# Gated attention as a pipeline over four groups, with one sigmoid at its end

### What is the reference?

```python
value = relu(x @ proj_v_w.T + proj_v_b)
ema_out = _multihead_damped_ema(x, ...)      # 8 lags, then relu
base = ema_out @ proj_mx_w.T + proj_mx_b
residual_weight = sigmoid(base[..., :size])
qk_gates = relu(base[..., size:size + QK + V])
intermediate = base[..., size + QK + V:]
qk, att_gate = qk_gates[..., :QK], qk_gates[..., QK:]
qkp = qk[..., None, :] * qk_weight + qk_bias
scores = einsum('bld,bmd->blm', query * scaling, key_t) + bias
attn = softmax(scores, axis=-1)
wout = einsum('blm,bmv->blv', attn, val_t)
h = relu(intermediate + wout * att_gate @ proj_h_w.T + proj_h_b)
out = res_in + residual_weight * (h - res_in)
```

### What was edited?

All four groups have buffers of their own for the input, the average, the gates, the values and the hidden result; queries, keys, scores and probabilities have two. TensorE projects up to two groups ahead, and the closing product moves from the bank of the scores to the bank of the queries, after all four projections are read. The softmax passes the negated maximum as the bias of four exponentials of 128x128, which also give the row sums. The maximum with zero of the values goes from VectorE to GpSimd, and so does the closing blend of the first three groups. ScalarE stores the residual weight's argument with the identity function, and one sigmoid over all four groups follows near the end.

```diff
--- before.py
+++ after.py
@@ -1357,106 +1357,184 @@
     wmx, wv, wh, mb = t.w["m_mx"], t.w["m_v"], t.w["m_h"], t.w["m_b"]
     with ExitStack() as ctx:
         sb = lambda n, s, d=F32: ctx.enter_context(nc.sbuf_tensor("m_" + n, s, d))
-        xg = sb("xg", [P, 2, TL, P])
...
+        xg, ema = sb("xg", [P, G, TL, P]), sb("ema", [P, G, TL, P])
+        acc, qk = sb("acc", [P, 2, TL, P]), sb("qk", [P, 2, TL, P])
+        q, k = sb("q", [P, 2, TL, P]), sb("k", [P, 2, TL, P])
+        rw, gate = sb("rw", [P, G, TL, P]), sb("gate", [P, G, 2, TL, P])
+        vt = sb("v", [P, G, TL, 256])
+        sc, pT = sb("sc", [P, 2, TL, P]), sb("pT", [P, 2, TL, P])
+        mx, sm = sb("mx", [P, 2, TL]), sb("sm", [P, 2, TL])
+        wg, hT = sb("wg", [P, 2, 2, TL, P]), sb("hT", [P, G, TL, P])
...
         cols = lambda a, n: seq(a)[:, :, n * SQ:n * SQ + SQ].rearrange("p l (i s) -> p i l s", i=TL)
         by_tile = lambda a: a.rearrange("p i (l s) -> p i l s", l=L1)
+        PIECES = (1, 2, 3, 0)
+        QUERY, SUM = ps[1], ps[1]
+
+        def blend(v, n, link):
+            link(v.tensor_tensor(hT[:, n], hT[:, n], xg[:, n], ALU.subtract))
+            link(v.tensor_tensor(hT[:, n], hT[:, n], rw[:, n], ALU.mult))
+            return v.tensor_tensor(cols(outT[:], n), by_tile(hT[:, n]), by_tile(xg[:, n]), ALU.add)
         @block.gpsimd
         def _(pool):
+            link = Chain(pool, blended)
             for n in range(G):
-                if n >= 2:
-                    pool.wait_ge(finished, n - 1)
-                nc.gpsimd.tensor_copy(by_tile(xg[:, n % 2]), cols(t.xT[:], n)).then_inc(x_ready, 1)
+                nc.gpsimd.tensor_copy(by_tile(xg[:, n]), cols(t.xT[:], n)).then_inc(x_ready, 1)
+            for n in range(G):
+                pool.wait_ge(v_added, n + 1)
+                nc.gpsimd.tensor_scalar(vt[:, n], vt[:, n], 0.0, None, ALU.max).then_inc(v_ready, 1)
+            pool.wait_ge(rw_ready, 1)
+            for n in range(G - 1):
+                pool.wait_ge(h_ready, n + 1)
+                link(blend(nc.gpsimd, n, link))
         @block.tensor
         def _(pe):
             def project(n):
-
                 pe.wait_ge(ema_ready, n + 1)
                 if n:
                     pe.wait_ge(activated, 4 * n)
-                for c in range(4):
-                    nc.tensor.matmul(ps[c][:], wmx[:, c * P:c * P + P], flat(ema[:, n % 2]), start=True, stop=True).then_inc(projected, 1)
+                for c in PIECES:
+                    nc.tensor.matmul(ps[c][:], wmx[:, c * P:c * P + P], flat(ema[:, n]), start=True, stop=True).then_inc(projected, 1)
             def values(n):
+                pe.wait_ge(x_ready, n + 1)
+                if n:
+                    pe.wait_ge(v_added, n)
+                if n == 3:
+                    pe.wait_ge(gated, 1)
+                for i in range(TL):
+                    last = nc.tensor.matmul(ps[4 + i // 2][:, 256 * (i % 2):256 * (i % 2) + 256], xg[:, n, i], wv[:],
+                                            start=True, stop=True)
+                last.then_inc(v_projected, 1)
+
+            def scores(n):
+                pe.wait_ge(qk_ready, 2 * n + 2)
+                if n:
+                    pe.wait_ge(masked, n)
+                for i in range(TL):
+                    last = nc.tensor.matmul(ps[6][:, i * P:i * P + P], q[:, n % 2, i], k[:, n % 2, i], start=True, stop=True)
+                last.then_inc(scored, 1)
+
+            def turn(n):
+                pe.wait_ge(probs, n + 1)
+                if n:
+                    pe.wait_ge(pT_ready, n)
+                for i in range(TL):
+                    last = nc.tensor.transpose(ps[7][:, i * P:i * P + P], sc[:, n % 2, i], t.ident[:])
+                last.then_inc(turned, 1)
+
+            def mix(n):
+                pe.wait_ge(v_ready, n + 1)
+                pe.wait_ge(v_added, min(n + 3, G))
                 if n:
                     pe.wait_ge(gated, n)
-                for i in range(TL):
...
                 pe.wait_ge(pT_ready, n + 1)
                 for c in range(2):
                     for i in range(TL):
-                        last = nc.tensor.matmul(ps[4 + c][:, i * P:i * P + P], vt[:, i, c * P:c * P + P], pT[:, i],
+                        last = nc.tensor.matmul(ps[4 + c][:, i * P:i * P + P], vt[:, n, i, c * P:c * P + P], pT[:, n % 2, i],
                                                 start=True, stop=True)
                 last.then_inc(mixed, 1)
-                if n + 1 < G:
-                    project(n + 1)
-                    values(n + 1)
+
+            def total(n):
+                pe.wait_ge(activated, 4 * G)
+                if n:
+                    pe.wait_ge(h_ready, n)
+                nc.tensor.matmul(SUM[:], wmx[:, 4 * P:5 * P], flat(ema[:, n]), start=True, stop=False)
                 pe.wait_ge(gated, n + 1)
-                nc.tensor.matmul(ps[6][:], wmx[:, 4 * P:5 * P], flat(ema[:, n % 2]), start=True, stop=False)
                 for c in range(2):
-                    last = nc.tensor.matmul(ps[6][:], wh[:, c], flat(wg[:, c]), start=False, stop=c == 1)
+                    last = nc.tensor.matmul(SUM[:], wh[:, c], flat(wg[:, n % 2, c]), start=False, stop=c == 1)
                 last.then_inc(summed, 1)
+
+            values(0)
+            project(0)
+            project(1)
+            values(1)
+            scores(0)
+            for n in range(2):
+                project(n + 2)
+                values(n + 2)
+                scores(n + 1)
+                turn(n)
+                if n:
+                    total(n - 1)
+                mix(n)
+            scores(3)
+            for n in range(2, G):
+                turn(n)
+                total(n - 1)
+                mix(n)
+            total(G - 1)
         @block.scalar
         def _(act):
             def average(n):
                 act.wait_ge(conv, n + 1)
-                nc.scalar.activation(flat(ema[:, n % 2]), flat(acc[:]), ACT.Relu).then_inc(ema_ready, 1)
+                nc.scalar.activation(flat(ema[:, n]), flat(acc[:, n % 2]), ACT.Relu).then_inc(ema_ready, 1)
             def activations(n):
+                if n >= 2:
+                    act.wait_ge(qk_ready, 2 * (n - 1))
+                act.wait_ge(projected, n * 4 + 1)
+                nc.scalar.activation(flat(qk[:, n % 2]), QUERY[:], ACT.Relu, bias=mb[:, 1:2]).then_inc(activated, 1)
+                for c in range(2):
+                    act.wait_ge(projected, n * 4 + 2 + c)
+                    nc.scalar.activation(flat(gate[:, n, c]), ps[2 + c][:], ACT.Relu, bias=mb[:, 2 + c:3 + c]).then_inc(activated, 1)
                 act.wait_ge(projected, n * 4 + 4)
-                nc.scalar.activation(flat(qk[:]), ps[1][:], ACT.Relu, bias=mb[:, 1:2]).then_inc(activated, 1)
...
+                nc.scalar.activation(flat(rw[:, n]), ps[0][:], ACT.Identity, bias=mb[:, 0:1]).then_inc(activated, 1)
+
+            def exponentials(n):
+                act.wait_ge(shifted, n + 1)
+                for i in range(TL):
+                    last = nc.scalar.activation(sc[:, n % 2, i], sc[:, n % 2, i], ACT.Exp, bias=mx[:, n % 2, i:i + 1],
+                                                accum_out=sm[:, n % 2, i:i + 1])
+                last.then_inc(exped, 1)
+
+            def copy_turned(n):
+                act.wait_ge(turned, n + 1)
+                if n >= 2:
+                    act.wait_ge(mixed, n - 1)
+                nc.scalar.activation(flat(pT[:, n % 2]), ps[7][:], ACT.Copy).then_inc(pT_ready, 1)
+
+            def hidden(n):
+                act.wait_ge(summed, n + 1)
+                nc.scalar.activation(flat(hT[:, n]), SUM[:], ACT.Relu, bias=t.w["m_hb"][:, 0:1]).then_inc(h_ready, 1)
             average(0)
             activations(0)
-            for n in range(G):
...
+            average(1)
+            activations(1)
+            average(2)
+            exponentials(0)
+            activations(2)
+            copy_turned(0)
+            average(3)
+            exponentials(1)
+            activations(3)
+            copy_turned(1)
+            hidden(0)
+            exponentials(2)
+            copy_turned(2)
+            hidden(1)
+            exponentials(3)
+            act.wait_ge(activated, 4 * G)
+            nc.scalar.activation(rw[:].rearrange("p n i s -> p (n i s)"), rw[:].rearrange("p n i s -> p (n i s)"),
+                                 ACT.Sigmoid).then_inc(rw_ready, 1)
+            copy_turned(3)
+            hidden(2)
+            hidden(3)
         @block.vector
         def _(dve):
@@ -1464,12 +1542,11 @@
             link = Chain(dve, chain_s)
             def running_average(n):
-
-                x, a = xg[:, n % 2], acc[:]
+                x, a = xg[:, n], acc[:, n % 2]
                 dve.wait_ge(x_ready, n + 1)
-                if n:
-                    dve.wait_ge(ema_ready, n)
-                link(v.tensor_scalar(flat(acc[:]), flat(xg[:, n % 2]), lags[:, 0:1], None, ALU.mult))
+                if n >= 2:
```

(93 more changed lines are left out.)

### Where does the old version spend its time?

The page is one execution under the profiler, slowest core; times in us unless marked ns, Lnnn a source line. Parts: engine busy times, 40 slices in busy tenths (PEclk is TensorE's granted clock), DMA queues, the critical chain, the costliest instruction groups (busy, mean ns, idle before and its releaser), DMA issues. The chain is left out here.

```text
span 1965.6 us, 60785 instructions
## 1 busy us (share of the span) xinstructions
PE 1348.8 (69%) x22862; PEld 1092.1 (56%) x22870; DVE 1125.3 (57%) x3872; ACT 651.2 (33%) x2380; POOL 748.7 (38%) x1612
## 2 busy tenths in 40 slices
PE   0899624576156315999379968888888888888442
PEld 0566413224134205999346637888888888888232
DVE  4455582695355673777657745555555555554763
ACT  4555321561123202444245622222222222222231
POOL 6333313681400334555435633333333333333211
PEclk9999856898578557999778985555555555555665
DMA  3650004304100313999100000000000000000001
GB/s 65 149 213 1 1 0 129 121 22 121 38 1 0 142 49 99 307 317 324 53 1 1 1 1 1 0 0 0 0 0 0 0 0 0 0 0 0 0 1 43
DMA packets 98709, 108.12 MB, mean 55 GB/s; under 512 B 30637, under 2 KB 76274, under 8 KB 98562
## 3 DMA queue, kind: packets, MB, share of 16 engines
q1 hardware_dynamic: 79298, 91.29, 14.7%
q0 software_dynamic: 6656, 9.55, 1.6%
q10 hardware_dynamic: 12672, 6.29, 1.2%
HBM read 83.74 MB, written 27.53 MB: 57 GB/s over the span
## 5 line engine op out<-in xcount | busy, mean ns | idle before, releaser
L2430 POOL COPY r_states<-gs_h 128x16 f32 x256 | 54.7, 214 | 380.4 <-DVE gs_h L2401 380.4
L2333 PE MATMUL gs_r<-gs_h,r_wh 128*128 128x8 bf16 x2048 | 97.7, 174 | 84.2 <-DVE gs_h L2401 84.2
L2419 POOL TENSOR_TENSOR gs_now<-gs_now 128x48 f32<-128x48 f32 x516 | 137.9, 267 | 20.2
L2361 ACT ACTIVATE gs_r<-gs_r 128x16 f32<-128x16 f32 x256 | 47.1, 184 | 276.7 <-PE gs_r L2333 276.7
L2401 DVE TENSOR_TENSOR_SCAN gs_h<-gs_weigh,gs_feed 128x48 f32<-128x48 f32 x256 | 65.9, 258 | 123.1 <-ACT gs_feed L2366 123.1
L2333 PEld LDWEIGHTS gs_r<-gs_h,r_wh 128*128 128x128 f16 x2048 | 74.8, 105 | 107.4 <-DVE gs_h L2401 107.4
L2394 DVE TENSOR_TENSOR gs_rh<-gs_r,gs_h 128x16 f32<-128x16 f32 x256 | 46.6, 182 | 150.7 <-ACT gs_r L2361 150.7
L1651 POOL DMA_INDIRECT expert_rows<-e_yb,e_xb x96 | 95.6, 996 | 95.6 <-DVE e_yb L1786 94.7
L2333 PE MATMUL gs_c<-gs_rleft,r_wh 128*128 128x8 bf16 x3072 | 118.0, 168 | 0.0
L2333 PE MATMUL gs_r<-gs_hleft,r_wh 128*128 128x8 bf16 x3072 | 118.0, 168 | 0.0
L2333 PE MATMUL gs_z<-gs_hleft,r_wh 128*128 128x8 bf16 x3072 | 117.8, 168 | 0.0
(11 more groups left out here) (549 smaller groups left out, 3695.8 us busy)
## 6 DMA issues: line engine op xcount, KB each, us to landing
f_w<-in_experts_W_dram SPq DMA_DIRECT2D x96, 512.0 KB, 5.1
tagged_in<-blank SPq DMA_DIRECT2D x12, 528.0 KB, 6.8
e_xb<-tagged_in SPq DMA_DIRECT2D x96, 66.0 KB, 4.7
ex_xb<-sorted_in SPq DMA_DIRECT2D x24, 256.0 KB, 5.2
sorted_out<-ex_yb ACTq DMA_DIRECT2D x16, 256.0 KB, 2.9
sorted_in<-zeros SPq DMA_DIRECT2D x6, 512.0 KB, 6.0
sorted_out<-ex_ylate ACTq DMA_DIRECT2D x8, 256.0 KB, 3.2
f_rows<-expert_rows SPq DMA_DIRECT2D x8, 256.0 KB, 5.1
```

The source lines that it names most:

```text
L2333: last = nc.tensor.matmul(bank[g][i][:, m * B:m * B + B], t.wh_parts[wpart][:, g, k, m * P:m * P + P], parts[hpart][:, k * B:k * B + B], s ...
L2361: nc.scalar.activation(r[:, i], bank[R][i][:], ACT.Sigmoid).then_inc(r_ready, 1)
L2419: g.tensor_tensor(now[k][:, slot].rearrange("p g w -> p (g w)"), full, full.bitcast(BF16)[:, 1:6 * W:2], ALU.subtract).then_inc(np_ready[k ...
L2430: g.tensor_copy(states[:, :, :, bass.ds(n, 1)].rearrange("p k b o -> p (k b o)"), h[:, (u + 1) % RH, :, 2]).then_inc(copied, 1)
```

### How long did it take before?

| | |
|---|---|
| median of three runs | 1966.52 us |
| profiled execution, its own time | 1967.43 us |
| its span | 1965.6 us |
| instructions | 60785 |
| TensorE matmul busy | 1348.8 us (69%) |
| VectorE busy | 1125.3 us (57%) |
| ScalarE busy | 651.2 us (33%) |
| GpSimd busy | 748.7 us (38%) |

### What was predicted before the run?

TensorE was to bound the steady part: fill 18, its remaining work 45, tail 4 and turns 3 us make 70 in place of 96.5. With 2 us allowed for ScalarE's order, 1966.5 - 24.5 = 1942.0 us, range 1935.5 to 1950.

### Did it help?

New time over old: 0.9837, so faster.

The changed kernel takes 1935.21 us (median of four runs, 1933.5 to 1936.29), the kernel before in the same comparison 1967.19. The ratio is 0.9837, 95% interval 0.982 to 0.9854: 32.0 us, or 1.6%, less. The prediction was 1942.0 us with a range of 1935.5 to 1950; the direction was right, the time lies just under the range, and the forecast saving was 7.5 us too small.

A forecast was written before the change was run, and what follows sets the result against it.

The forecast's parts named there:

- the overlap: In the stage, four groups that ran almost one after the other would take 70 us in place of 96.5.
- the saving passes whole to the end: Behind the stage: what follows depends on it only by its end, so all 24.5 us should come off 1966.5.
- TensorE's work per group: In the stage: 14.1 us a group, unchanged, 56.4 in all; 11 done early, 45 left nearly back to back.
- turns: In the stage: 3 us of turns that wait for an exponential or a reciprocal.
- ScalarE's order: Third and fourth exponentials behind an earlier group's closing activation, long sigmoid ahead of the last probabilities' copy: 2 us allowed.
- the last gating: At the end of the stage: a gating of 1.3 us, counted in the closing 4 us.
- The fill: Start of the stage: average 4.5 us, first projection 6.4, second projection, values and first scores about 7: 18 us.
- the steady part: Part of the stage where TensorE becomes the bound, with 45 us of its work nearly back to back.
- VectorE's load: In the stage: softmax subtraction and sum, maximum and most of the blend leave VectorE, 13.8 to about 9.7 us a group.
- the tail: End of the stage: gating 1.3 us, hidden 0.7, blend 2.1, together 4 us.
- five table loads of 1.28 us: On ScalarE in the stage: five of seven table loads go, while twelve short exponentials come.
- slower case: Fixed orders stall all engines and GpSimd's slow blends hold back the end: over 26 us of waits, about 1970 us; chance 0.02.

### Why was the prediction right in its direction and short in its size?

**The main cause.** The stage, from the first lag product to the last blend, fell from 96.50 to 66.65 us because the four groups overlap: with buffers for all groups and the new orders, each engine may start on the next group while others finish the last. With the new order and buffers but all of the old work, the stage took 66.20 us and the kernel 1936.2 us (ratio 0.9842), as good as the whole change with 1935.21 (0.9837). With the old order and the new softmax and maximum, the stage took 92.96 us and the kernel 1962.83 (0.9982). Which of the buffers and orders are needed for it was not tried one by one. The prediction had named the overlap, and that the saving passes whole to the end: 29.85 of the 31.5 us between the profiled spans lie in the stage. Both held.

A smaller part is TensorE's clock (the granted clock, as a share of full speed). With extra products that kept TensorE busy in the old order, the stage had a granted clock of 0.94 in place of 0.78 and took 91.96 us, 4.54 less. The new order with the old work ran at 0.94 too and took 66.20, so 25.8 of its 30.3 us remain at the same granted clock. Up to 2.8 us of them may still be clock, as the first projection took 6.46 us in the run with the extra products and 3.70 with the new order.

**The step that failed: TensorE's work per group.** The prediction took 14.1 us of TensorE a group, read at a granted clock of 0.84 of the kernel before, as a fixed amount, 56.4 in all. It counted 11 us of that as done by the end of the first scores and set the other 45 us for the rest, nearly back to back. In the trace TensorE is busy for only 35.3 us from the end of the first scores (557.6) to the end of the last closing product (600.4). Of the 10 us in between, 7.3 are work that became shorter, 49.1 us in the whole stage in place of 56.4, and 2.8 were done earlier, 13.8 us by the end of the first scores in place of 11. Waits on that way were 7.5 us; the prediction had 3 us for turns, 2 for ScalarE's order and 1.3 for the last gating. From the end of the first scores to the last closing product the prediction thus had 51.3 us, the trace 42.8. The overlap came as foreseen; the term that was mis-sized is TensorE's work, 45 us where 35.3 were measured.

Those 14.1 us contained the slow clock: 4 transposes in 1.12 us and a mixing in 3.78, at a granted clock of 0.50, after 5.3 us of idling. In the new order the same mixing takes about 2.0 us, at 1.00, and TensorE's busy time in the stage went from 58.87 to 49.13 us for the same 200 records. With the extra products in the old order the mixing fell to 2.05 us, so the idle time is what costs the clock. The new order is not free of it: the fourth projection, after 3.3 us of idling, took 5.40 us, the third 3.60.

**The fill.** Predicted 18 us to the end of the first scores, measured 16.9. The prediction kept the first projection at 6.4 us; it took 3.70, since the values' products had run just ahead of it and were slow in its place, in a wait that was there anyway. With these products put behind the projection it took 6.19 us and the stage grew by 2.65.

**Who binds.** The prediction made TensorE the bound of the steady part. That failed too: up to 571.8 us VectorE was busy for 28.8 of 31.1 us and TensorE for 23.1, and TensorE waited 3.3 us for VectorE's fourth average. After that it was a chain through three engines: VectorE waited 3.35 us, up to 584.61, for exponentials that stood behind an earlier group's closing activation. That order on ScalarE the prediction had seen and priced at 2 us. In the trace the third exponentials began 1.7 us after their maxima were ready, the fourth 1.2, and the last copy of turned probabilities 1.5 us after its transposes; what these three cost the stage was not measured by itself.

**The lighter softmax and GpSimd's share.** The prediction counted on VectorE's load falling from 13.8 to about 9.7 us a group, which holds only for the three groups whose blend moves. The instructions taken away make 13.8 us in the whole stage (21 of 0.69 us, less four short ones of 0.17), 3.5 a group; its busy time fell by 9.1. Most of the other 4.7 us are VectorE's instructions that took longer beside GpSimd's, such as the last three of the blend, 0.94 us longer each. Putting all the work back made the last closing activation 3.5 us later, and the end 0.45 us earlier. What was won on the way was given back in the tail: for the last closing activation and the blend the prediction had 0.7 + 2.1 = 2.8 us, the trace has 6.89. VectorE's three blend instructions took 1.63 us each beside GpSimd, and GpSimd, which could not start before the single sigmoid at 594.3, wrote last. With all blends on VectorE and the rest of the change kept the stage took 64.15 us, 2.05 less than with all of the old work; the kernel's time of 1933.94 us is not told apart from either.

**The single sigmoid.** The prediction counted five table loads of 1.28 us as taken off ScalarE and gave them no price of their own. With a sigmoid in each group of the changed kernel three of the five came back, and the stage was 67.39 us, 0.74 more. That is a balance and not the loads' own price: the tail was 4.0 us shorter, as GpSimd could begin early, and the last closing activation came 4.7 us later.

**The other side.** The prediction's slower case needed GpSimd's blends to hold back the end by over 26 us. They did hold it back, by 2.5.

In sum, fill, middle and tail were 16.9 + 42.8 + 6.9 = 66.6 us in place of 18 + 51.3 + 2.8, rounded to 72. The middle and the fill gave 9.6 us more than counted, the tail took 4.1 of them back. That is, up to rounding, 5.4 of the 7.5 us by which the forecast saving was short; the other 2.1 us lie outside the stage, where no instruction changed and where profiled executions of these kernels differ by as much. That the two errors inside the stage partly cancel is luck; the middle alone was 8.5 us off.

### What carries over to other kernels?

Before a stage's busy time is used as the length of a new schedule, look at the granted clock at which it was read and at the idle time ahead of its records: waits that the change removes also shorten the work behind them. Before work is handed to an idle engine, ask whether somebody will wait for it at the end and whether it reads beside the engine that it relieves; here the order alone gave all of the gain, and 8 us less on VectorE, with three blends on GpSimd in exchange, gave none. A single late operation that all results need, like the one sigmoid for four groups here, can save little where the table loads it removes were hidden, and holds back whoever could have started early.

### What did the runs show of the hardware that was not expected?

- A maximum with zero over 128x1024 f32 takes 2.9 us on GpSimd and 0.69 on VectorE; beside it, VectorE's division of 128x512 took 1.55 us in place of 0.69. Of the two instructions for queries and keys, which have a single tensor input each, the one that began 1.5 us into the maximum took 0.53 us and the next 1.25.
- A table load on ScalarE is not held back by the wait of the activation that needs it: in the kernel before it ran at 577.72 us, while its exponential waited until 581.96:

```profile
577.72 1.28 ACT L1450 ACT_TABLE_LOAD   x1
...
581.96 0.63 ACT L1450 ACTIVATE m_sc<-m_sc 128x512 f32<-128x512 f32 x1 [2.96 <-DVE m_sc L1498]
```

After each of its seven loads ScalarE had still to wait for another engine, at least 0.45 us, before the next result that others needed from it. Where ScalarE is behind, a load counts: with four sigmoids in the changed kernel one began 1.8 us after the maxima that its exponentials needed.

- Twenty matmuls (40 records) whose result nobody reads, put into a wait, shortened a stage of 96.5 us by 4.54 us.
